# Graph attention on eight cores: column statistics of chunks 1 and 2 with the small operand standing in the array

### What does this kernel compute?

```python
h = input @ W
e = leaky_relu((h @ a_src)[:, None] + (h @ a_dst)[None, :], negative_slope=0.2)
valid = (adj > 0) & (h.sum(axis=1) != 0)[None, :]
att = softmax(where(valid, e, -1e9), axis=1);  att = where(valid, att, 0)
L = valid.sum(axis=1)
attention = where(att >= 1e-4, att, 0) * L[:, None]
attention = where((att.max(axis=1) > 1e-4)[:, None], attention, 0)
x = layernorm(x + elu(h + attention @ h))
```

### Which lines change?

For chunks 1 and 2 the operands change places: the 7 columns of parts of D and E stand in the array and mask or branch streams past them, 384 or 256 columns at once. A tile's mask and branch go to two groups of 32 columns of the array, even tiles to groups 0 and 1, odd tiles to groups 2 and 3, so the totals of a chunk lie in four bands of partitions of one PSUM bank. That bank is zeroed by VectorE ahead of each chunk. ScalarE copies the totals to SBUF, TensorE adds up the bands and turns them to one row per partition by a matmul with `pick`, and VectorE copies the result to `sums` and `count`. The points in the loops where this is done are constants; the spreading of chunk 1's least kept weight moves from iteration 60 to 62. `branch_parts` gets a first column of zeros, so that both operands have 7. Chunk 0 keeps the old form.

```diff
--- before.py
+++ after.py
@@ -57,7 +57,9 @@
     LEAD_GAIN = (64, 12)
     SUMS_AFTER = 3
     TAU_AFTER = 4
-    TAU_AT = (60, 58)
+    ROWS_COPY_AT = (57, 53)
+    ROWS_TURN_AT = (58, 54)
+    TAU_AT = (62, 58)
     LOAD_AFTER = 7
     OVER_LEAD = 2
     OUT_AT = 3
@@ -71,6 +73,7 @@
     SCALED_FIRST = 12
     RHO_AT = 10
     SPREAD_AT = 8
+    CLEAR_AT = 54
 
     REST_AT = {"negatives": (16, 18), "elu": (44, 48), "moments": (46, 50), "normalised": (56, 60)}
     GATED_AT = ((1, 24), (2, 18))
@@ -122,7 +125,10 @@
         E_col = sb("E_col", [P, NT])
         rest = sb("rest", [P, 4, NT])
         mask_parts = sb("mask_parts", [P, NT, 7], bf16)
-        branch_parts = sb("branch_parts", [P, NT, 6], bf16)
+        branch_parts = sb("branch_parts", [P, NT, 7], bf16)
+        fold = sb("fold", [P, 32])
+        pick = sb("pick", [P, 3])
+        totals_sb = sb("totals_sb", [P, max(WIDTHS[1:])])
         minus_D = sb("minus_D", [P, NT])
         twice_E = sb("twice_E", [P, NT])
         x_col = sb("x_col", [P, 2, NR])
@@ -168,6 +174,7 @@
         s_ps, k_ps = rho_ps, tau_ps[0]
         cols_ps = [stat_ps[1], stat_ps[0], rho_ps[0], rho_ps[1]]
         SK = 8
+        TOTALS = 32 * 3 + 7
 
         banks_zeroed = sem("banks_zeroed")
         consts_zeroed = sem("consts_zeroed")
@@ -220,6 +227,10 @@
         at_least_b = sem("at_least_b")
         branch_done = sem("branch_done")
         stat_done = sem("stat_done")
+        pick_ready = sem("pick_ready")
+        bank_cleared = sem("bank_cleared")
+        totals_copied = sem("totals_copied")
+        totals_turned = sem("totals_turned")
         direct_done = sem("direct_done")
         direct_copied = sem("direct_copied")
         sums_ready = sem("sums_ready")
@@ -391,8 +402,8 @@
             return min(NC * NT, (c + 1) * NT + j + 1 + LEAD + gain)
 
 
-        sums_at = [min(j for j in range(NT) if weights_until(c, j) >= (c + 2) * NT) + SUMS_AFTER
-                   for c in range(NC - 1)]
+        for c in range(NC - 1):
+            assert weights_until(c, ROWS_COPY_AT[c] - 2) >= (c + 2) * NT
 
         def weights_of(c, j):
 
@@ -469,6 +480,7 @@
             nc.gpsimd.memset(ones_col[:, :], 1.0).then_inc(ones_ready, 1)
             nc.gpsimd.memset(ident[:, :], 0.0).then_inc(consts_zeroed, 1)
             nc.gpsimd.memset(a3[:, 2:3], 1.0).then_inc(consts_ready, 1)
+            nc.gpsimd.memset(column(branch_parts, 0), 0.0).then_inc(parts_ready, 1)
             nc.gpsimd.memset(eps_col[:, :], EPS).then_inc(consts_ready, 1)
             pool.wait_ge(consts_zeroed, 1)
             nc.gpsimd.affine_select(out=ident[:, :], in_=ident[:, :], compare_op=ALU.not_equal,
@@ -664,7 +676,12 @@
                         if g == NT + RHO_AT:
                             rho_copy(2)
                     made = weights_until(c, j - 1)
-                    if c + 1 < NC and j == TAU_AT[c] + 2:
+                    if c + 1 < NC and j == ROWS_COPY_AT[c]:
+                        act.wait_ge(stat_done, (c + 2) * NT)
+                        nc.scalar.copy(totals_sb[0:TOTALS, 0:WIDTHS[c + 1]],
+                                       stat_ps[(c + 1) % 2][0:TOTALS, 0:WIDTHS[c + 1]])\
+                          .then_inc(totals_copied, 1)
+                    if c + 1 < NC and j == TAU_AT[c] + 1:
                         tau_copy(c + 1)
                     if c and j == OUT_AT:
                         out_copy(c - 1)
@@ -756,10 +773,10 @@
             def twice_parts():
 
                 dve.wait_ge(D_split, 6)
-                nc.vector.tensor_scalar(branch_parts[:, :, 0:3], mask_parts[:, :, 1:4], -2.0, None, ALU.mult)\
+                nc.vector.tensor_scalar(branch_parts[:, :, 1:4], mask_parts[:, :, 1:4], -2.0, None, ALU.mult)\
                   .then_inc(parts_ready, 1)
                 dve.wait_ge(E_split, 6)
-                nc.vector.tensor_scalar(branch_parts[:, :, 3:6], mask_parts[:, :, 4:7], -1.0, None, ALU.mult)\
+                nc.vector.tensor_scalar(branch_parts[:, :, 4:7], mask_parts[:, :, 4:7], -1.0, None, ALU.mult)\
                   .then_inc(parts_ready, 1)
 
             def too_spread():
@@ -811,6 +828,29 @@
                 nc.vector.scalar_tensor_tensor(
                     out=place, in0=tau_ps[c % 2][:, 0:WIDTHS[c]], scalar=E_even[:, j:j + 1],
                     in1=place, op0=ALU.is_le, op1=ALU.mult).then_inc(p_dve, 1)
+
+            def picks():
+
+                nc.vector.tensor_reduce(fold[:, :], ident[:, :].rearrange("p (q r) -> p r q", r=32),
+                                        AX.X, ALU.add).then_inc(pick_ready, 1)
+                dve.wait_ge(pick_ready, 1)
+                nc.vector.tensor_reduce(pick[:, 0:1], fold[:, 1:4], AX.X, ALU.add).then_inc(pick_ready, 1)
+                nc.vector.tensor_reduce(pick[:, 1:2], fold[:, 4:7], AX.X, ALU.add).then_inc(pick_ready, 1)
+                nc.vector.tensor_copy(pick[:, 2:3], fold[:, 0:1]).then_inc(pick_ready, 1)
+
+            def clear(c):
+
+                if c == 2:
+                    dve.wait_ge(sums_ready, 3)
+                nc.vector.memset(stat_ps[c % 2][:, :], 0.0).then_inc(bank_cleared, 1)
+
+            def turned_sums(c):
+
+                dve.wait_ge(totals_turned, c)
+                turned = o_ps[:, 0:3 * NRC[c]].rearrange("p (r k) -> p r k", k=3)
+                nc.vector.tensor_copy(rows(sums, c)[:, :, 0], turned[:, :, 0]).then_inc(sums_ready, 1)
+                nc.vector.tensor_copy(rows(sums, c)[:, :, 1], turned[:, :, 1]).then_inc(sums_ready, 1)
+                nc.vector.tensor_copy(rows(count, c), turned[:, :, 2]).then_inc(sums_ready, 1)
 
             def row_sums(c):
                 dve.wait_ge(stat_done, (c + 1) * NT)
@@ -937,6 +977,9 @@
                     twice_parts()
                 if j == SPREAD_AT:
                     too_spread()
+                if j == CLEAR_AT:
+                    picks()
+                    clear(1)
             ahead = NT
             for c in range(NC):
                 for j in range(NT):
@@ -946,11 +989,12 @@
                         if g == NT + SUMS_AFTER - 1:
                             row_sums(0)
                             threshold(0)
+                            clear(2)
                     ahead = weights_until(c, j - 1)
                     if not is_pools(c, j):
                         kept(c, j)
-                    if c + 1 < NC and j == sums_at[c]:
-                        row_sums(c + 1)
+                    if c + 1 < NC and j == ROWS_TURN_AT[c] + 1:
+                        turned_sums(c + 1)
                         threshold(c + 1)
                     if j == 1:
                         row_gate(c)
@@ -1160,6 +1204,31 @@
             pe.wait_ge(K_ready, 2)
             nc.tensor.transpose(k_ps[0:1, 0:P], d_least[:, :], ident[:, :]).then_inc(least_turned, 1)
 
+            def tiled_stats(c, j):
+
+
+                if j == 0:
+                    pe.wait_ge(bank_cleared, c)
+                at, w = 64 * (j % 2), WIDTHS[c]
+                stat, place = stat_ps[c % 2], branches_before(c, j) % NV
+                nc.tensor.matmul(stat[at:at + 7, 0:w], mask_parts[:, j, :], mask_of(c, j),
+                                 start=(j < 2), stop=(j >= NT - 2))
+                nc.tensor.matmul(stat[at + 32:at + 39, 0:w], branch_parts[:, j, :], branch[:, place, 0:w],
+                                 start=(j < 2), stop=(j >= NT - 2)).then_inc(stat_done, 1)
+
+            def turn_totals(c):
+
+                pe.wait_ge(totals_copied, c)
+                pe.wait_ge(pick_ready, 4)
+                if c == 1:
+                    pe.wait_ge(h_copied, NH)
+                else:
+                    pe.wait_ge(g_ready, NRC[0])
+                for i in range(NRC[c]):
+                    last = nc.tensor.matmul(o_ps[:, 3 * i:3 * i + 3], totals_sb[0:TOTALS, i * P:(i + 1) * P],
+                                            pick[0:TOTALS, :], start=True, stop=True)
+                last.then_inc(totals_turned, 1)
+
             def row_stats(c, j):
 
 
@@ -1172,13 +1241,12 @@
                     pe.wait_ge(branch_done, branches_before(c, j) + 1)
                 if g == 0:
                     pe.wait_ge(valid_copied, 1)
-                    pe.wait_ge(parts_ready, 2)
+                    pe.wait_ge(parts_ready, 3)
 
                     pe.wait_ge(rho_link, 1)
-                if j == 0 and c == 1:
-                    pe.wait_ge(cols_copied, NQ)
-                if j == 0 and c == 2:
-                    pe.wait_ge(sums_ready, 3)
+                if c:
+                    tiled_stats(c, j)
+                    return
                 stat, m = stat_ps[c % 2], mask_of(c, j)
                 for i in range(NRC[c]):
                     last = nc.tensor.matmul(stat[:, SK * i:SK * i + (1 if direct else 7)],
@@ -1190,7 +1258,7 @@
                     at = branches_before(c, j) % NV
                     for i in range(NRC[c]):
                         last = nc.tensor.matmul(stat[:, SK * i + 1:SK * i + 7],
```

(6 more changed lines are left out.)

### Where does the old version spend its time?

The page is one execution under the profiler, slowest core; times in us unless marked ns, Lnnn a source line. Parts: engine busy times, 40 slices in busy tenths (PEclk is TensorE's granted clock), DMA queues, the critical chain, the costliest instruction groups (busy, mean ns, idle before and its releaser), DMA issues.

```text
span 233.9 us, 4608 instructions; the slowest of 8 cores (230.2 to 233.9 us)
## 1 busy us (share of the span) xinstructions
PE 197.9 (85%) x1623; PEld 129.6 (55%) x1623; DVE 195.4 (84%) x463; ACT 153.8 (66%) x314; POOL 127.1 (54%) x166
## 2 busy tenths in 40 slices
PE   8698539899986299899999979999999699999900
PEld 7013439766435256566655646665656358888800
DVE  2003799999999999999999899999999776999560
ACT  2012889875777599799999689898999227800020
POOL 1015856997232089878778556676675636900000
PEclk9999967999996569999999999999999979999975
DMA  3998999999399927736754533843400002000100
GB/s 65 288 345 135 151 157 170 166 138 157 57 177 142 170 43 136 137 50 104 128 95 79 91 50 58 137 71 55 88 0 1 0 3 90 1 0 5 65 7 28
DMA packets 6798, 22.46 MB, mean 96 GB/s; under 512 B 1008, under 2 KB 1520, under 8 KB 6768
## 3 DMA queue, kind: packets, MB, share of 16 engines
q0 software_dynamic: 4608, 16.78, 44.4%
q1 hardware_dynamic: 2160, 5.31, 7.2%
HBM read 38.34 MB, written 0.52 MB: 166 GB/s over the span
## 4 chain that ended last, share of the span: by engine, by line
PE 38%; DVE 33%; DMA 9%; issue 7%; POOL 4%; ACT 3%; SPq 2%; DVEq 0%; ACTq 0%
PE acc_ps L1239 34%; DVE q_sb L800 18%; DVE mask L700 7%; DMA q_sb<-in_xT 5%; DMA mask<-in_adjT 5%; POOL q_sb L514 3%; DVE q_sb L811 2%; PE stat_ps L1192 2%; PE stat_ps L1184 2%; ACT branch L604 1%; POOL mask L467 1%; SPq L431 1%; ACT above L643 1%; DVE tau_sb L836 1%; DVE tau_sb L839 1%
## 5 line engine op out<-in xcount | busy, mean ns | idle before, releaser
L1239 PE MATMUL acc_ps<-q_sb,hD 128*128 128x384 f32 (+1 forms) x384 | 123.6, 469 | 3.5 <-DVE q_sb L811 2.0
L604 ACT ACTIVATE branch<-q_sb,b_steep 128x384 bf16<-128x384 f32 (+1 forms) x178 | 95.3, 568 | 22.5 <-DVE q_sb L800 22.1
L514 POOL TENSOR_TENSOR q_sb<-q_sb,above 128x384 f32<-128x384 f32 (+1 forms) x86 | 77.0, 909 | 39.2 <-ACT above L643 38.1
L800 DVE SCALAR_TENSOR_TENSOR q_sb<-rho_ps,b_col,mask 128x384 f32<-128x384 f32 (+1 forms) x188 | 97.0, 558 | 0.2
L1239 PEld LDWEIGHTS acc_ps<-q_sb,hD 128*128 128x128 f32 x384 | 70.3, 193 | 37.8 <-POOL q_sb L514 10.2
L643 ACT ACTIVATE above<-tau_row,E_steep 128x384 bf16<-128x384 f32 (+1 forms) x86 | 49.0, 582 | 1.0 <-POOL q_sb L514 0.2
L1184 PEld LDWEIGHTS stat_ps<-mask_parts,mask 128*128 128x128 bf16 x512 | 29.0, 98 | 35.8 <-ACT branch L604 21.9
L1184 PE MATMUL stat_ps<-mask_parts,mask 128*128 128x7 bf16 (+1 forms) x512 | 31.9, 168 | 16.2 <-ACT branch L604 15.8
L467 POOL DMA_DIRECT2D mask<-in_adjT x32 | 21.2, 672 | 31.0 <-DMA q_sb<-in_xT 15.1
L811 DVE SCALAR_TENSOR_TENSOR q_sb<-tau_ps,E_even,q_sb 128x256 f32<-128x256 f32 (+1 forms) x74 | 35.3, 517 | 1.3 <-ACT tau_row L612 1.3
L700 DVE TENSOR_SCALAR mask<-mask 128x1536 bf16<-128x1536 bf16 (+2 forms) x32 | 29.1, 908 | 1.5 <-DMA mask<-in_adjT 1.5
(11 more groups left out here) (125 smaller groups left out, 111.2 us busy)
## 6 DMA issues: line engine op xcount, KB each, us to landing
mask<-in_adjT POOLq DMA_DIRECT2D x16, 384.0 KB, 8.5
mask<-in_adjT POOLq DMA_DIRECT2D x8, 768.0 KB, 8.1
q_sb<-in_xT SPq DMA_DIRECT2D x8, 512.0 KB, 10.4
mask<-in_adjT POOLq DMA_DIRECT2D x8, 512.0 KB, 5.3
q_sb<-in_x_own SPq DMA_DIRECT2D x1, 512.0 KB, 3.2
out_dram<-q_sb SPq DMA_DIRECT2D x2, 192.0 KB, 2.4
out_dram<-q_sb SPq DMA_DIRECT2D x1, 128.0 KB, 2.5
W_sb<-in_W SPq DMA_DIRECT2D x1, 64.0 KB, 1.9
```

The source lines that it names most:

```text
L514: nc.gpsimd.tensor_tensor(place, place, above[:, m % NB, 0:WIDTHS[c]], ALU.mult)\
L604: nc.scalar.activation(branch[:, n % NV, 0:WIDTHS[c]], weights_of(c, j)[0], ACT.Sigmoid, bias=b_steep[:, j:j + 1], scale=STEEP).then_inc(b ...
L800: nc.vector.scalar_tensor_tensor(out=place, in0=rho_ps[c % 2][:, 0:WIDTHS[c]], scalar=b_col[:, j:j + 1], in1=mask_of(c, j), op0=ALU.max, o ...
L1239: nc.tensor.matmul(acc_ps[c % 2][:, 0:WIDTHS[c]], hD[:, j, :], weights_of(c, j)[0], start=(j == 0), stop=(j == NT - 1)).then_inc(mm_done, 1)
```

### What were the times without the change?

| | before |
|---|---|
| time, median of 3 | 236.2 us (234.62 to 236.29) |
| profiled execution | 235.68 us, span 233.9 us |
| spans of the cores | 230.2 to 233.9 us |
| mean granted TensorE clock of the cores | 0.915 to 0.934 |
| busy TensorE / VectorE / ScalarE / GpSimd | 197.9 / 195.4 / 153.8 / 127.1 us |
| statistics matmuls over mask, L1184 | x512, 31.9 us busy, 168 ns mean |
| statistics matmuls over branch, L1192 | x470, 28.9 us busy, 166 ns mean |
| products, L1239 | x384, 123.6 us busy, 469 ns mean |

### Faster or slower?

The kernel now needs 2.6% more time.

The changed kernel took 242.06 us, median of 4 runs (241.84 to 242.23), against 235.6 us: ratio 1.0255, interval 1.0216 to 1.0293. It is 6.5 us slower, where the forecast was 239.1 us (234.5 to 245). In the experiments some executions were disturbed and show a lower TensorE clock on one die; unless said otherwise, every time and difference given is of the others. The profiled execution took 241.84 us, its slowest core (core 4) spanned 239.9 us, and the cores' mean granted TensorE clocks were 0.897 to 0.924.

What follows compares the result with a forecast made beforehand. The prediction took VectorE to bound the kernel, with TensorE close behind. Its terms, 1.2 + 0.5 + 0.8 + 0.8 = +3.3 us, less some 0.4 for TensorE's lead, gave 239.1 us, range 234.5 to 245.

Steps and rivals of the forecast that it cites:

- VectorE is the tighter engine, so TensorE's time is worth little there: In both 20 us windows VectorE is busy 20.00, TensorE 19.86 and 19.78; TensorE savings count only where VectorE waits.
- The column groups overlap and the streaming is about even: Chunks 1 and 2 statistics: eight matmuls take 0.6 us, 0.3 at full overlap, against 0.61; TensorE even or 5 us lighter.
- the slow side, streaming at fp32 pace: Column groups stream at fp32 pace: 0.5 us more per four tiles in chunk 1, 0.35 in chunk 2; up to 247.
- Picks and clears cost 1.2 + 0.5 us on the path: Added VectorE work: four small pick operations with the first clear about 1.2 us, the second clear 0.5.
- Each wait for sums grows by 0.8 us: VectorE's waits of 0.51 and 1.32 us each grow 0.8, behind two more products, a ScalarE copy and a TensorE turn.
- a lead of TensorE: TensorE, slightly ahead through its cheaper statistics, takes some 0.4 us off the summed loss.
- The sum held nothing else between the readings of sums: The sum listed only picks and clears, two longer waits and the lead: +3.3 us, less some 0.4.
- Behind the last threshold nothing is saved: Behind the second threshold TensorE had already run dry for 1.99 us and the following products are unchanged: no saving.
- The way to a faster kernel, TensorE ahead with the copy and turn hidden: TensorE well ahead: waits of 0.51 and 1.32 us vanish, first threshold earlier, last products without backlog; 233 us.

### Why the prediction had the direction right and the size too small

The main cause: the totals, once summed, are handed over by a copy on ScalarE and a turn on TensorE, behind two products, and VectorE, the engine that sets the pace, stands still meanwhile. With the old statistics kept and only the hand-over added to the kernel that already had the added VectorE work, the time rose from 238.6 to 242.8 us, 4.2 us. The profiled executions place 3.5 us of this: 3.3 in the two waits for the sums, 0.9 in the stretches ahead of them, less 0.7 behind the second. The added VectorE work alone made 235.8 into 238.6, 2.8 us (interval 1.6 to 3.2), of which its own operations hold 1.8. Together that is 7.0 us on that chip; the changed kernel, which wasn't run there, measured 6.5 and 7.5 us in two other comparisons. With streamed statistics, the added work and the sums read directly, the kernel took 237.6 and 238.9 us in two executions, the same as with the added work alone.

The forecast was 239.1 us, a loss of 2.9 on the 236.2 known then; measured were 242.06 against 235.6, a loss of 6.5. Its sum holds less than half of that, and the time lies in the stated range (234.5 to 245) because the range was wide.

- **VectorE is the tighter engine, so TensorE's time is worth little there.** Right. VectorE was busy for 20.00 of 20 us in the windows 100 to 120 and 160 to 180 us before and after, and the kernel with streaming but no hand-over was no slower than the one with the added work alone.
- **The column groups overlap and the streaming is about even.** Right in its outcome. The forecast took an overlap of about 2.4 times from fp32 rows (their x8 are eight records of four matmuls, not eight matmuls) and allowed for a full one; it is full: four matmuls start within 0.02 us and the next four 0.16 us later. Eight occupy 0.44 us against 0.61 for the 24 short ones, inside the forecast's 0.3 to 0.6; the slow side, streaming at fp32 pace, did not come. The products that follow fill 2.77 us instead of 2.66, so a round of four tiles in chunk 1 shrinks by only 0.06 us. The Trainium skill, TensorEngine Tiling (Array Packing), Key Properties, says that changing the tiling mode drains TensorE. The trace agrees in kind: the product series' record of 2.85 us is almost over (0.08 us left) when the statistics start, where before 0.17 us of 2.83 were left; the ends of these records are modelled.
- **Picks and clears cost 1.2 + 0.5 us on the path.** The rows agree: 1.2 us, and 0.6 with the wait ahead of the second clear. But the kernel with only this work was 2.8 us slower (1.6 to 3.2). In its profile two operations on `branch_parts` held VectorE for 1.8 to 2.0 us instead of 0.3 on four cores, under GpSimd's multiplies, and TensorE's clock fell behind the last threshold on all eight cores instead of four. That the added work caused either isn't shown. Moving the picks and the first clear into the idle first 20 us took 242.3 down to 240.8 us, with intervals that overlap.
- **Each wait for sums grows by 0.8 us.** This is the term that was mis-sized most: they grew by 1.4 and 1.8 us, 3.2 together instead of 1.6. The forecast listed the pieces and then took off a lead of TensorE that did not exist. The timelines of ScalarE and TensorE behind chunk 1's last statistics, which start at 132.98 us on core 4, show them:

```profile
133.38 0.48 ACT L681 COPY totals_sb<-stat_ps 103x384 f32<-103x384 f32 x1 [0.31 <-PE stat_ps L1216]
...
133.24 1.56 PE L1307 MATMUL acc_ps<-q_sb,hD 128*128 128x384 f32 x4
134.63 0.73 PE L1228 MATMUL o_ps<-pick,totals_sb 103*128 103x3 f32 x6
```

  The copy hides in the shadow of the two products; they take 1.39 us and the turn 0.73. The reading came 2.2 us after the first product started (135.40 - 133.24), while before it followed the last statistics by 0.2 us (132.03, products from 131.85). Of these 2.0 us more, 0.6 did not show as a wait, since TensorE's statistics had slipped by 1.4 us and VectorE's arrival, with its added work, by 2.0.
- **The sum held nothing else between the readings of sums.** Missed: besides the waits, VectorE took 0.7 us more from the first reading to the second and 1.5 more from there to the third; in a second profile of the changed kernel these were 1.5 and 0.7. The spread of chunk 1's threshold comes after products 60 and 61 now, and VectorE waited 0.90 us for it on five of eight cores (on two in the second profile), a wait that the kernel before did not have. The threshold's operations of chunk 1, with one of 0.76 us under a GpSimd multiply, took 2.85 us from the reading instead of 2.63.
- **Behind the last threshold nothing is saved.** In the median right, 45.0 us against 44.9 from the last reading of sums to VectorE's end, but by luck: two changes cancelled that the forecast did not have. The last threshold's operations took 3.27 us instead of 4.07, as the later reading met fewer of GpSimd's multiplies. And before, TensorE ran dry (had no work) for 1.99 to 2.00 us, and behind it four of eight cores kept a granted clock of 1.00 while four fell to 0.79 in the mean of 8 us, which cost them 9.76 - 8.07 = 1.69 us; after, it ran dry for 2.48 us and the clock fell on all eight cores.
- **The way to a faster kernel, TensorE ahead with the copy and turn hidden.** It failed at its first step, since the round shrank by 0.06 us of 3.27. With the turn one product sooner both waits fell by 0.6 us, yet that kernel measured 242.96 us, no better: 0.5 us came back in each threshold, and an untouched stretch ahead was 0.8 us longer in its profile.

### What carries over to other kernels?

When an engine off the critical path gets a cheaper form, follow its result to the reader on the critical engine: here 24 short matmuls became 8 long ones at no cost, while an extra copy and an extra matmul between the last sum and its use, with two products in the queue ahead, cost 4.2 us by the medians. Don't subtract a lead that the cheaper engine is supposed to build up before the round time, products included, shows one. One-time work on an engine that is busy for 20.00 of 20 us costs what its rows hold (1.8 us here) or more (the loss was 1.6 to 3.2), and is better placed in its idle start. A median over cores can hide two groups: look at each core before a stretch is called unchanged.

### What did the runs show of the hardware?

- Four bf16 matmuls with 7 standing columns each, in four column groups, run wholly side by side: the first four of 384 columns start within 0.02 us and the next four 0.16 us later, at a granted clock of 1.00 (2.4 GHz) from 126 to 130 us.
- Small VectorE operations were held up by GpSimd's multiplies. A 128x2 or 128x3 operation takes 0.16 us, and up to 0.90 us where a 0.92 us multiply of GpSimd is under way; it ends with that multiply. One that starts at 189.92 with 0.83 us ends at 190.75, where a series of three multiplies (188.09, 2.65 us) ends at 190.74:

```profile
189.92 0.83 DVE L879 TENSOR_TENSOR tau_sb<-tau_sb,sums 128x2 f32<-128x2 f32 x1
...
188.09 2.65 POOL L526 TENSOR_TENSOR q_sb<-q_sb,above 128x384 f32<-128x384 f32 x3 [1.69 <-ACT above L655]
...
53.58 3.54 DVE L717 TENSOR_SCALAR mask<-mask 128x1536 bf16<-128x1536 bf16 x1
```

  The Trainium skill, SBUF — State Buffer, Terms, describes a port pair that VectorE and GpSimd share and that one of them holds for a full instruction while the other is blocked; the ends above agree with that. It makes a date of reading matter: at the last hand-over, sums read 0.64 us sooner gave 0.46 back. It isn't confined to small operations: of VectorE's 128x1536 mask operations, 0.54 us long when undisturbed, one took 3.54 us in the changed kernel (53.58 to 57.12), while GpSimd worked on without a gap.
- TensorE's granted clock can fall or stay after the same idle time: before, with 1.99 to 2.00 us dry behind the last threshold, it fell to 1.2 GHz for a time on four cores and stayed at 2.4 GHz on four, and this was worth 1.69 us a core. After 2.48 us dry it fell on all eight.
